# A four-block transformer with a recurrence on one core: the value products of an attention in one turn, the recurrence of all batches on 64 partitions, router and set-up steps moved

## What was changed

The four value products of an attention become one turn of TensorE, after the last transpose. The scan runs on 64 partitions with 32 columns, where it ran on 128 with 16, and is written out where it was a hardware loop over 16 positions. The last batch's input to the scan is written straight into the scan's buffer, and the other batches' inputs are loaded while phase one still runs. The router's steps are placed in phase two, behind the key product of its first batch. Folding, averaging and their stores come behind the first attention, with another order of the first loads. All of ORDER and LEAD are new (not shown).

```diff
-    for turn in (("M", 0), ("M", 1), ("TR", 0), ("M", 2), ("TR", 1), ("VA", 0), ("M", 3), ("TR", 2), ("VA", 1),
-                 ("TR", 3), ("VA", 2), ("VA", 3)):
+    for turn in (("M", 0), ("M", 1), ("TR", 0), ("M", 2), ("TR", 1), ("M", 3), ("TR", 2), ("TR", 3), ("VA", 0)):
...
     s += qkv("q1", "k1", "v1", load="w0", lenmask=True) + attention(16, "causal", lenmask=True)
+    s += [("FOLD", {}), ("MOD1", {}), ("MOD2", {})]
...
-def keep_steps():
-
-    return [("X6", dict(dst="cn")), ln("cn", "xn", 1e-5), t("xn", "xT", ("L3_n1_g", "L3_n1_b")),
-            ("KEEP1", {}), ("KEEP2", {}), ("KEEP3", {}), ("FB", dict(k=0, m=3))]
...
-    s += qkv("L3_q", "L3_k", "L3_v", scale=1.0 / 16, keep=True)
+    s += qkv("L3_q", "L3_k", "L3_v", scale=1.0 / 16, keep=True,
+             then=[("KEEP1", {}), ("KEEP2", {}), ("KEEP3", {}), ("FB", dict(k=0, m=3))])
...
-    return it * STREAMS + j
+    return it * STREAMS + STREAMS - 1 - j
...
@@ sync @@
-            load("const", cols_sb[:, :], cols)
-            load("fold", fold_sb[:, 0:SQUARE + C * NS], fold_in)
-            for j in range(2):
-                sp.dma_start(buf[j]["x"][:, :], x[batch(j, 0), :, :]).then_inc(loaded_x[j], DMA)
+            load("w0", w0_sb[:, 0:half_w0], w0_in[:, 0:half_w0])
+            load("cols", cols_sb[:, :], cols)
+            sp.dma_start(buf[first]["cs"][:, :], ctx_in[batch(first, 0), :, :]).then_inc(loaded_c[first], DMA)
+            load("w0b", w0_sb[:, half_w0:], w0_in[:, half_w0:])
...
             for s, _, it in phase1.sequence("sp"):
+                if s.kind == "ST" and s.j == last_out and it == rounds[s.j] - 1:
+                    scan_inputs()
                 run(phase1, s, it)
...
-            load("scan", scan_sb, u_dram.rearrange("h n b t -> (h n) b t"))
-            load("scan", a_sb, a_in)
...
@@ tensor @@
-                    if s.g == 0:
-                        copied(ph, s, it, "V")
-                        take(ph, s, it)
-                    copied(ph, s, it, "TR%d" % s.g)
-                    out = bank[ph.bank(s, it)[0]]
+                    copied(ph, s, it, "V")
+                    out = take(ph, s, it)
...
-                    for h in range(per_group):
-                        mm = pe.matmul(out[h * width:(h + 1) * width, s.g * S:(s.g + 1) * S], v[:, s.g * per_group + h, :],
-                                       b["score"][:, s.g, h, :], start=True, stop=True)
-                    if s.g == GROUPS - 1:
-                        fill(mm, ph, s, it)
+                    for g in range(GROUPS):
+                        copied(ph, s, it, "TR%d" % g)
+                        for h in range(per_group):
+                            mm = pe.matmul(out[h * width:(h + 1) * width, g * S:(g + 1) * S], v[:, g * per_group + h, :],
+                                           b["score"][:, g, h, :], start=True, stop=True)
+                    fill(mm, ph, s, it)
...
-            def token(t, u):
-                out = bank[u % 2][:, 0:HALF]
-                pe.matmul(out, a_sb, scan_sb[:, :, bass.ds(t - 1, 1)].rearrange("p b t -> p (b t)"), start=True, stop=False)
-                pe.wait_ge(scan_act, t - 1)
-                pe.matmul(out, a_sb, silu_sb[:, :, bass.ds(t - 1, 1)].rearrange("p b t -> p (b t)"),
-                          start=False, stop=True).then_inc(scan_mm, 1)
...
-            with pe.Fori(0, S // TOKENS - 1) as part:
-                for u in range(TOKENS):
-                    token(part * TOKENS + (TOKENS + u), u)
...
+            for t in range(2, S):
+                out = bank[t % 2][0:NS, 0:B]
+                pe.matmul(out, a_sb, scan_sb[0:NS, :, t - 1], start=True, stop=False)
+                pe.wait_ge(scan_act, t - 1)
+                pe.matmul(out, a_sb, silu_sb[:, :, t - 1], start=False, stop=True).then_inc(scan_mm, 1)
...
@@ scalar @@
+            for t in range(1, S):
                 act.wait_ge(scan_mm, t)
-                act.activation(silu_sb[:, :, bass.ds(t, 1)].rearrange("p b t -> p (b t)"), bank[u % 2][:, 0:HALF],
-                               ACT.Silu).then_inc(scan_act, 1)
...
+                act.activation(silu_sb[:, :, t], bank[t % 2][0:NS, 0:B], ACT.Silu).then_inc(scan_act, 1)
```

More of the change, by code:

```diff
@@ L207, in parts @@
     if engine == "pe":
-        return [] if s.kind in ("MASK0", "RES", "CTXM", "LN", "AFF", "KX", "M") else [""]
+        return [] if s.kind in ("MASK0", "RES", "CTXM", "LN", "AFF", "KX", "M", "KEEP1") else [""]
     if engine == "act":
-        mine = (s.kind in ("T", "AT", "F1", "U", "KEEP2", "TR") or s.kind == "K" and s.lenmask
-                or s.kind == "Q" and not s.keep or s.kind == "VA" and s.g == GROUPS - 1)
+        mine = (s.kind in ("T", "AT", "F1", "U", "MOD1", "KEEP2", "TR") or s.kind == "K" and s.lenmask
+                or s.kind == "Q" and not s.keep or s.kind == "VA")
         return [""] if mine else []
@@ L220, in parts @@
         return [""] if s.keep or s.lenmask else []
-    return [] if s.kind in ("T", "K", "SC", "SL", "TR", "VA", "AT", "F1", "F2", "U", "KEEP2") else [""]
+    return [] if s.kind in ("T", "K", "SC", "SL", "TR", "VA", "AT", "F1", "F2", "U", "MOD1", "KEEP2") else [""]
 class Phase:
@@ L235, in __init__ @@
                 s.before = dict(last)
-                if kind in ("VA", "F2") and not s.takes:
+                if kind == "F2" and not s.takes:
                     s.begin = last[kind]
@@ L268, in __init__ @@
                     self.tasks[engine].append(next(left[int(j)]))
-                    while self.tasks[engine][-1][0].kind == "FB":
+                    while self.tasks[engine][-1][0].kind in ONCE:
                         self.tasks[engine].append(next(left[int(j)]))
@@ L279, in assign @@
             slots[id(s)] = [int(table[n + g]) if table else (n + g) % BANKS for g in range(s.takes)]
-            n += s.takes if s.kind != "FB" else 0
+            n += s.takes if s.kind not in ONCE else 0
         self.use = {}
@@ L292, in sequence @@
                 it = r + ahead
-                if 0 <= it < self.iters[s.j] and (s.kind != "FB" or s.j == self.folder and it == 0):
+                if 0 <= it < self.iters[s.j] and (s.kind not in ONCE or s.j == self.folder and it == 0):
                     yield s, part, it
@@ L332, in t, with qkv @@
     return ("T", dict(src=src, dst=dst, gb=gb, need=need))
-def qkv(q, k, v, ksrc="xT", scale=None, qb=None, kb=None, keep=False, load=None, lenmask=False):
+def qkv(q, k, v, ksrc="xT", scale=None, qb=None, kb=None, keep=False, load=None, lenmask=False, then=[]):
     o = dict(heads=16, keep=keep, load=load, lenmask=lenmask)
-    return [("K", dict(o, w=k, src=ksrc, b=kb)), ("Q", dict(o, w=q, src="xT", b=qb, scale=scale)),
+    return [("K", dict(o, w=k, src=ksrc, b=kb))] + then + [("Q", dict(o, w=q, src="xT", b=qb, scale=scale)),
             ("KX", dict(o, b=kb)), ("V", dict(o, w=v, src=ksrc, restore=load == "w0" or keep))] + ([("LEN", dict(first=load == "w0"))] if lenmask else [])
@@ L343, in early_kv @@
     o = dict(heads=heads, src="cT", load=load)
-    return {"VA2": [("K", dict(o, w=k, b=kb)), ("KX", dict(heads=heads, b=kb))]}, [("V", dict(o, w=v))]
+    return {"TR2": [("K", dict(o, w=k, b=kb)), ("KX", dict(heads=heads, b=kb))]}, [("V", dict(o, w=v))]
 def out_proj(w, b, res, dst, ahead=[]):
@@ L511, in build @@
         stored_u = per_stream(sem, "stored_u")
[L512 to L513 removed]
+        loaded = {n: sem(f"loaded_{n}") for n in ("const", "cols", "rows1", "fold", "w0", "w0b", "w1", "w2",
+                                                  "tab0", "tab_self", "tab2", "scan", "a", "prog", "w3")}
         set_up = sem("set_up")
         tab_causal = sem("tab_causal")
[L516 to L517 removed]
+        strip_ready, mod_out = sem("strip_ready"), sem("mod_out")
+        keep_wrote = sem("keep_wrote")
         scan_mm, scan_act, scan_state = sem("scan_mm"), sem("scan_act"), sem("scan_state")
@@ L541, in heads_of, with once, tables_read @@
             return b["V16"] if heads == 16 else b["V8"]
-        fold_sb = buf[0]["score"][:, 1:3, :, :].rearrange("p g h t -> p (g h t)")
+        tab2 = tab_sb[:, 2, :, :].rearrange("p h t -> p (h t)")
+        fold_sb = tab2[:, 0:SQUARE + C * NS]
         win_sb = fold_sb[:, 0:SQUARE].rearrange("p (k n) -> p k n", k=C)
         bmat_sb = fold_sb[:, SQUARE:SQUARE + C * NS].rearrange("p (k n) -> p k n", k=C)
[L546 to L553, removed]
+        prog_sb = w2_sb[:, 0:B * NS].rearrange("p (b n) -> p b n", b=B)
+        wprog_sb = tab2[0:NS, 3 * D:4 * D]
+        bprog_sb = tab2[0:B, 4 * D:5 * D]
+        mod_sb = tab2[0:B, 5 * D:6 * D]
+        meanT_sb = tab2[0:NS, 6 * D:6 * D + B]
+        nth = tab2[:, 7 * D:7 * D + 1]
+        silu_sb = w0_sb[0:NS, 0:S * B].rearrange("p (b t) -> p b t", t=S)
+        def once(ph, kind):
+            return next(s for s in ph.streams[ph.folder] if s.kind == kind)
+        def tables_read(engine):
+            for steps in phase1.streams:
```

(143 more changed lines are left out.)

179 lines of the change are left out of this document (80 added, 99 removed).

## The program it belongs to

```python
# any attention
scores = einsum('bhqd,bhkd->bhqk', q, k) / sqrt(hd) + bias
out = einsum('bhqk,bhkd->bhqd', softmax(scores), v)          # the value products

# block 2: recurrence over t for every batch, 64 states
U = (xn @ W_in.T + b_in) @ Bmat

def step(s, u_t):
    s = jax.nn.silu(s @ A.T) + u_t
    return (s, s)
_, states = jax.lax.scan(step, jnp.zeros((builder_state.shape[0], S), U.dtype), U.transpose(1, 0, 2))
x = residual + einsum('tbs,sh->bth', states, Cmat) + (program_probs.mean(axis=1) @ W_prog.T + b_prog)

# block 3: router, of batch 0
block_repr = k.reshape(B, 2, 64, D).mean(axis=2)
r = relu(block_repr @ r_w1.T + r_b1) @ r_w2.T + r_b2
keep0 = sigmoid(r[0, :, 0]) > 0.5
```

## Baseline

| what | value |
|---|---|
| time, median of 3 (lowest to highest) | 3680.25 us (3680.07 to 3682.05) |
| profiled execution, its own time / its span | 3677.5 us / 3675.5 us |
| TensorE busy over the span, granted clock | 93%, 0.963 |
| VectorE, ScalarE, GpSimd busy | 61%, 42%, 41% |
| TensorE busy, 800 to 2400 us (phase one) | 1497 of 1600 us |
| TensorE busy, 2900 to 3600 us (phase two) | 699 of 700 us |
| folding products and average end, first transpose of phase one starts | 22.06 us, 22.61 us |
| last U written by ScalarE, first product of the scan | 2631.82 us, 2638.99 us |
| last activation of the scan starts, its clock from 2650 to 2750 us | 2767.11 us, 0.50 |
| first state product of phase two (L878), behind the router's steps | 2779.67 us |

### Profiler output for the unedited kernel

How to read it: one execution, slowest core, us unless ns; L and a number is a source line. 1 busy time by engine, 2 the same in 40 slices (tenths; PEclk the granted TensorE clock), 3 DMA queues, 4 the chain that set the end, 5 groups by cost and what they waited for, 6 DMA issues and landing times.

```text
span 3675.5 us, 85946 instructions
## 1 busy us (share of the span) xinstructions
PE 3408.8 (93%) x31154; PEld 2750.5 (75%) x31154; DVE 2256.0 (61%) x12091; ACT 1551.3 (42%) x3878; POOL 1519.3 (41%) x1874
## 2 busy tenths in 40 slices
PE   6799989989999998999999899898797999999998
PEld 4577767777777777777777677776596888888886
DVE  3666766766666666676666676765104666566663
ACT  1344444444444444444444444444212444444443
POOL 1344444443444444444444444443102544444453
PEclk8899999999999999999999999999658999999999
DMA  5000000000000000000000000000200000000000
GB/s 200 3 6 6 6 6 8 6 9 6 6 6 6 8 6 9 6 8 5 6 11 7 6 8 6 8 4 3 88 0 9 13 24 22 24 22 24 19 12 11
DMA packets 38596, 59.24 MB, mean 16 GB/s; under 512 B 4528, under 2 KB 36528, under 8 KB 37040
## 3 DMA queue, kind: packets, MB, share of 16 engines
q1 hardware_dynamic: 38192, 53.82, 4.5%
HBM read 44.34 MB, written 9.47 MB: 15 GB/s over the span
## 4 chain that ended last, share of the span: by engine, by line
PE 84%; ACT 5%; issue 5%; DVE 4%; DMA 1%; POOL 1%; SPq 0%; DVEq 0%; POOLq 0%; ACTq 0%
PE B L752 14%; PE B L807 12%; PE B L852 11%; PE B L863 10%; PE B L820 9%; PE B L786 7%; PE B L759 6%; PE B L842 4%; PE B L742 4%; PE B L829 3%; ACT xT L978 2%; ACT score L995 1%; PE B L835 1%; DVE score L1147 1%; PE B L767 1%
## 5 line engine op out<-in xcount | busy, mean ns | idle before, releaser
L674 POOL TENSOR_TENSOR score<-score,nmax 128x512 f32<-128x512 f32 (+1 forms) x1024 | 1004.4, 996 | 842.4 <-DVE nmax L1147 841.1
L995 ACT ACTIVATE score<-B 128x512 f32<-128x512 f32 (+1 forms) x1024 | 576.8, 571 | 708.8 <-PE B L807 704.2
L807 PE MATMUL B<-const_sb,score 128*128 128x128 f32 x3840 | 603.1, 282 | 42.4 <-POOL score L674 16.5
L668 POOL TENSOR_TENSOR rstd<-var,half 128x1 f32<-128x1 f32 x449 | 254.1, 567 | 870.6 <-DVE var L1230 868.7
L807 PEld LDWEIGHTS B<-const_sb,score 128*128 128x128 f32 x3840 | 433.4, 142 | 162.3 <-issue 93.4
L852 PE MATMUL B<-xT,w_sb 128*128 128x128 f32 x3328 | 443.0, 282 | 23.5 <-ACT xT L978 21.0
L1147 DVE CUSTOM_DVE_ANT_0 score<-B,const_sb 128x128 f32<-128x128 f32 x1792 | 401.6, 286 | 76.0 <-PE B L786 40.5
L852 PEld LDWEIGHTS B<-xT,w_sb 128*128 128x128 f32 x3328 | 403.6, 194 | 58.7 <-issue 28.3
L820 PE MATMUL B<-score,V 128*32 128x128 f32 (+1 forms) x7680 | 425.3, 287 | 21.7 <-ACT score L995 10.8
L752 PE MATMUL B<-xT,w_sb 128*128 128x128 f32 x3072 | 420.6, 284 | 23.6 <-ACT xT L978 14.2
L978 ACT ACTIVATE xT<-B,cols_sb 128x128 f32<-128x128 f32 x770 | 309.3, 455 | 311.9 <-PE B L742 310.5
(11 more groups left out here) (135 smaller groups left out, 4421.1 us busy)
## 6 DMA issues: line engine op xcount, KB each, us to landing
cs<-in_ctx_in_dram SPq DMA_DIRECT2D x64, 128.0 KB, 3.1
w_sb<-in_w_in_dram SPq DMA_DIRECT2D x1, 7168.0 KB, 30.0
w_sb<-in_w_in_dram SPq DMA_DIRECT2D x1, 4224.0 KB, 14.1
x<-in_x_dram SPq DMA_DIRECT2D x32, 128.0 KB, 2.1
x<-cn SPq DMA_DIRECT2D x32, 128.0 KB, 2.0
x<-x SPq DMA_DIRECT2D x32, 128.0 KB, 2.1
e<-mod SPq DMA_DIRECT2D x32, 128.0 KB, 3.6
out_dram<-cn SPq DMA_DIRECT2D x32, 128.0 KB, 2.1
```

The lines of the kernel that those rows point to most:

```text
L674: pool.tensor_tensor(sc, sc, b["nmax"][:, s.g, 0:n].unsqueeze(2).to_broadcast([P, n, S]), ALU.subtract).then_inc(sub_ready[j], 1)
L807: mm = pe.transpose(out[:, h * S:(h + 1) * S], b["score"][:, s.g, h, :], ident)
L995: act.activation(b["score"][:, s.g, 0:wide, :].rearrange("p h t -> p (h t)"), src[:, 0:wide * S], ACT.Exp, scale=-1.0).then_inc(free, 1)
```

## A guess before measuring

The prediction took TensorE to set the pace in both phases; value products 150, scan 30, borders 7 and 8, and start 10 sum to 205 us less, so 3475 us, 8 times in 10 between 3390 and 3570.

## Measured

Run time went down by 6.0%.

The kernel takes 3459.9 us (3455.67 to 3461.83, four runs) against 3681.15 us of the kernel before, run beside it: 0.9397 of the time, 95% interval 0.9381 to 0.9413. That is 221 us less. The profiled execution has a span of 3457.7 us, against 3675.5.

A forecast was written before the change was run, and what follows sets the result against it.

The forecast's parts named there:

- What bounds: Both phases: TensorE sets the pace, busy 1497 of 1600 us in phase one and 699 of 700 in phase two.
- The value products: Attention, both phases: one turn in place of four saves at most 1.0 us an attention, 0.6 taken, 150 us in all.
- The strongest way to the other side: Phase one: late value products and new orders leave TensorE waiting on ScalarE, some 100 us longer, kernel about 3740 us.
- The scan: Scan between the phases: written out with weights half as wide, about 0.77 us a position, 30 us less; 15 if width is worth nothing.
- The borders of the scan: Last U to scan: 7.2 us mostly go; scan to phase two's first state product: about 8 of 12.6 us go.
- The start: Kernel start: first transpose moves from 22.6 us to about 12, but loads still have to arrive; 10 us less.

## Afterwards

### Why the prediction was right

The forecast was 3475 us, 205 us less; measured were 3459.9 us, 221 less. The main cause of the outcome is that TensorE changes between its 128x128 form and the 128x32 form of the value products far less often. One change out and back costs 0.22 us: with a wide product put between the groups of the merged turn the kernel took 3646.74 us, with a narrow one in the same places 3476.89 us, a difference of 170 us over 768 places. The new kernel has 655 such changes out and back fewer, 144 us by this price.

- **What bounds.** The claim was that TensorE sets the pace, as it was busy 94% of phase one and all of phase two, so that shorter turns shorten the kernel. It held: in phase one TensorE's busy time fell by 111 us and the stage by 120, and behind the first score product of phase two by 46 us and 47.
- **The value products**, forecast as 150 us from a turn of 0.36 us and the 0.13 us longer turn ahead of it. The stages got shorter by 120.4 us in phase one and 46.6 in phase two: 167 us, or 0.65 us an attention where 0.6 was taken. The reading that much of a value turn was paid for entering and leaving the narrow form was right: eight value products hold TensorE for 0.36 us ahead of a wide product and for 0.24 us ahead of a narrow one, and 32 in one turn for 1.01 us. The Trainium skill states of such a change, in "TensorEngine Tiling (Array Packing)", Key Properties, that changing the tiling mode drains the TensorE. The traces agree that a change costs time, 0.22 us out and back; that a drain is what the time goes into, no run here shows.
- **The size of that term is in part luck.** It was a bound of 1.0 us an attention with a share of 0.6 taken without working it out. The bound left only 0.16 us for the eight products themselves, where 0.24 were measured inside a merged turn; with the measured 0.22 us for each of the three turns taken away, the most was 0.66 us. So 0.6 came close because the bound was too high by about as much as the guess took off.
- **How often the form changes.** Counted in the two traces, value products border on another kind of work 1806 times before and 496 times after. That is 903 and 248 changes out and back. All changes of form together fall by the same 1310, from 2357 to 1047, so no other kind of change became rarer. The 655 fewer, 144 us at 0.22, are the greater part of the 167 us; that the rest comes from the new orders of turns is argued and not shown.
- **The strongest way to the other side** was that the late products leave TensorE waiting on ScalarE. This is real: with the products merged and the old orders kept, the kernel took 3604.26 us, only 75 us less. In phase one TensorE's idle time rose from 208 to 267 us, and 42 of these 59 us are waits for ScalarE. With the new orders it is 199 us. The new orders with the old, separate turns were not run. The nearest is the new kernel with the wide products between the groups, at 3646.74 us. About 17 us of that are the extra products themselves, and it has 1016 changes out and back where the kernel before has 903, which is 25 us: without both it would take about 3605 us. The kernel before, less the 36 us of the scan and the 15 us of its borders and the start, is at 3630. So by this estimate the new orders alone are worth some 25 us, and the merging gives its full 144 only with them. The prediction had no term for the new orders.
- **The scan**, forecast as 30 us with 0.77 us a position; measured 35.9 us with 0.73. The loop gave 15 us: with the scan written out alone the kernel took 3664.79 us, 14.5 less. The other 21 us come with the narrower products, whose weight load fell from 0.25 to 0.15 us. Width and columns were changed together and not tried apart.
- **The borders of the scan**, forecast as 7 and 8 us; measured 5.3 and 5.3. In the first, 3.5 us stay between the last U's weight load and the first activation, for which the table load of the activation (1.28 us) and the load of the scan's matrix (a wait of 2.5 us) stand in the trace. In the second, the forecast was for the first state product of phase two, which stood behind the router's steps, 12.6 us behind the scan. It now starts 0.6 us behind the scan, but the router's products only moved to the other side of it: they still lie in front of the first score product, 18.1 us behind the scan (23.4 before).
- **The start is the step that missed.** The forecast was that the first transpose moves from 22.6 to about 12 us and that 10 us of it reach the end. The transpose moved further, to 5.25 us, but the first subtraction gained only 4.4 us, because GpSimd does its work in order and stood until 29.0 us at the mask of a table that is needed much later. And the folding and averaging products, 11.4 us from 39.0 to 50.4, are as much on the path behind the first attention as they were ahead of it, since the other streams have nothing ready to fill in: from the first to the second attention's subtraction the new kernel takes 11.0 us more than the old one. So of the start alone nothing reached the end; if the 11.4 us are put down to it and not to phase one, the start lost 7 us, and the value products with the new orders gave some 178 (an estimate from these figures). The first U of phase one starts at 277.8 us, against 281.1. With the mask moved back by eight turns of GpSimd, the kernel took 3446.17 us, 13.7 less than the change.

By the stages of the profiled executions the forecast has 17 us too little for the value products, 6 too little for the scan, 4 too much for its borders and 6 too much for the start. These partly cancel, so that the sum is off by 13.

### What to carry to other kernels

Read the price of a turn of TensorE from start to start, not from busy times, and look at the neighbours: if a turn is longer just where its neighbour has another shape of tile, the change of shape is what costs, and products of one shape belong together. Grouping them delays what waits for them, so the order of the turns has to be made anew with it; here the grouping alone gave 72 us over the two phases (75 of the kernel's time) and both gave 167. When work is moved earlier, follow each engine's queue from there to the next hand-over: one waiting instruction in an in-order engine gives the gain back.

### What the runs showed of the hardware

- Leaving the 128x32 form and entering it again costs TensorE 0.22 us (170 us over 768 places), about as much as the eight products of one group cost inside a merged turn (0.24 us).
- The 32x128 form of the score products has a like price: between 300 and 2400 us in the kernel after, the turn of four transposes takes 0.44 us ahead of another 128x128 turn (median of 302) and 0.53 us ahead of a 32x128 one (14) as well as ahead of a 128x32 one (34).
- In the hardware loop a position of the scan took 1.03 us where the same instructions written out take 0.89 (1.01 and 0.89 as means of the whole scan). The granted clock was 0.50 in both. Which part of the loop costs the 0.14 us (its addresses from registers or its waits) was not tried.
- An instruction of 64 partitions and 64x64 weights shortened the product on the path of the scan from 0.61 to 0.42 us at the same clock of 0.50, though it had twice the columns.
